# Routing of the experts ahead of the first attention step, and expert operands written on their diagonals

## What was changed

The routing goes first: the gates are computed in one VectorE product, crossed through ScalarE, transposed and merged before the first row maxima, and three quanta are done before step 0. The other 29 stand in step 0 and in those of steps 1 to 34 that don't begin a pair of heads. The operands `hm` and `mq` are cleared once by GpSimd, and VectorE then copies the wanted columns on the diagonal and clears the ones used before. The reciprocal of the softmax sum, which had scaled the gates, scales the merged rows; the core's own half of the gates is scaled later. The diff, cut to its core:

```diff
-STEP_OF = QUANTUM
+FIRST_QUANTA = QUANTA[:3]
+LATER_STEPS = [s for s in range(len(STEPS) - SETS) if s % SETS or not s]
+STEP_OF = dict(zip(QUANTA[len(FIRST_QUANTA):], LATER_STEPS))
...
-GELU_AT = {STEPS[STEP_OF[1, G, 1] + 1]: G for G in range(GROUPS)}
+TURNED_IN = {G: STEPS.index(x) for x, G in TURN_AT.items()}
+GELU_AT = {STEPS[min(STEP_OF[1, G, 1] + 3, TURNED_IN[G] - 1)]: G for G in range(1, GROUPS)}
...
+        def diagonal(first, n):
+            return slice(first, first + (n - 1) * (E + 1) + 1, E + 1)
...
@@ GpSimd
-            pool.memset(own_expert[:, :, :], 0.0).then_inc(const_made, 1)
-            pool.wait_ge(const_made, 3)
-            pool.affine_select(out=own_expert[:, :, :], in_=own_expert[:, :, :], compare_op=ALU.not_equal, fill=1.0,
-                               base=0, pattern=[[1, E], [-1, E]], channel_multiplier=0).then_inc(const_made, 1)
+            pool.memset(mq[:, :, :, :, :], 0.0).then_inc(const_made, 1)
...
-            pool.tensor_tensor(L, L, Ls, ALU.mult).then_inc(masked, 1)
...
+            pool.wait_ge(merged_read, 1)
+            pool.memset(hm[:, :, :, :, :], 0.0).then_inc(hm_cleared, 1)
@@ ScalarE, ahead of the steps
+            act.wait_ge(gates_turned, 1)
+            for u in range(2):
+                op = act.activation(crossed[head(u), :], pM[head(1 - u), 0:NT * E], ACT.Copy, scale=half[head(1 - u), 1:2])
+            op.then_inc(gates_crossed, 1)
...
@@ VectorE
             def turn(G):
                 dve.wait_ge(gh_turned, G + 1)
-                dve.tensor_tensor(hm[:, :, :, :, :].rearrange("p c j e m -> p (c j) e m"),
-                                  pF[:, 0:2 * P128].rearrange("p (a m) -> p a m", m=E).unsqueeze(2).to_broadcast([P128, 8, GE, E]),
-                                  own_expert[:, G * GE:(G + 1) * GE, :].unsqueeze(1).to_broadcast([P128, 8, GE, E]),
-                                  ALU.mult).then_inc(hm_done, 1)
+                rows = hm[:, :, :, :, :].rearrange("p c j e m -> p (c j) (e m)")
+                if G:
+                    dve.memset(rows[:, :, diagonal(GE * (G - 1), GE)], 0.0)
+                else:
+                    dve.wait_ge(hm_cleared, 1)
+                dve.tensor_copy(rows[:, :, diagonal(GE * G, GE)],
+                                pF[:, 0:2 * P128].rearrange("p (a m) -> p a m", m=E)[:, :, GE * G:GE * (G + 1)]).then_inc(hm_done, 1)
 
             def experts_operand(l):
...
-                dve.tensor_tensor(mq[:, l % 2, :, :, :], mT[:, :, :].unsqueeze(2).to_broadcast([P128, KT, 2, E]),
-                                  own_expert[:, 2 * l:2 * l + 2, :].unsqueeze(1).to_broadcast([P128, KT, 2, E]),
-                                  ALU.mult).then_inc(mq_done, 1)
+                rows = mq[:, l % 2, :, :, :].rearrange("p c u m -> p c (u m)")
+                if l >= 2:
+                    dve.memset(rows[:, :, diagonal(2 * (l - 2), 2)], 0.0)
+                dve.tensor_copy(rows[:, :, diagonal(2 * l, 2)], mT[:, :, 2 * l:2 * l + 2]).then_inc(mq_done, 1)
...
+            def gates():
+                dve.wait_ge(ex_done, 1)
+                dve.wait_ge(route, 4)
+                dve.tensor_tensor(W, Lx, Ls, ALU.mult).then_inc(w_ready, 1)
...
@@ TensorE, ahead of the steps
-            warm(28, pO)
+            warm(40, pO)
             turn_input(0)
             turn_input(1)
+            logits(0)
             fill(FIRST_FILLS[0])
-            logits(0)
             logits(1)
-            for f in FIRST_FILLS[1:]:
+            for f in FIRST_FILLS[1:6]:
                 fill(f)
-            pe.wait_ge(mask_made, 2)
-            for x in FIRST_SHARED[:10]:
-                shared(x)
-            pe.wait_ge(cos_done, FIRST_ROPES)
             pe.wait_ge(w_ready, 1)
...
+            fill(FIRST_FILLS[6])
             pe.wait_ge(gates_read, 1)
...
             mm.then_inc(mg_done, 1)
+            fill(FIRST_FILLS[7])
+            pe.wait_ge(mg_kept, 1)
...
+            mm.then_inc(merged, 1)
+            pe.wait_ge(cos_done, FIRST_ROPES)
+            for x in FIRST_SHARED[:2]:
+                shared(x)
+            quantum(FIRST_QUANTA[0], 0)
+            quantum(FIRST_QUANTA[0], 1)
+            for x in FIRST_SHARED[2:4]:
+                shared(x)
+            quantum(FIRST_QUANTA[1], 0)
+            quantum(FIRST_QUANTA[1], 1)
+            for x in FIRST_SHARED[4:]:
+                shared(x)
+            quantum(FIRST_QUANTA[2], 0)
+            quantum(FIRST_QUANTA[2], 1)
```

More of the change, by code:

```diff
@@ L211, in attend @@
         W = L
+        Lx = OT[:, 0:2, :].rearrange("p a q -> p (a q)")
         own_gates = sb("own_gates", [P128, QN])
@@ L228, in attend @@
         mg = hm[:, 0, 2:4, :, :].rearrange("p a b e -> p (a b e)")
+        crossed = hm[:, 1, 0:2, :, :].rearrange("p a b e -> p (a b e)")
         gh = sb("gh", [P128, 2, Q4])
@@ L236, in attend @@
         mask = sb("mask", [P128, BANK], BF16)
-        own_expert = sb("own_expert", [P128, E, E], BF16)
         sel = sb("sel", [P128, QT])
@@ L295, in attend @@
         ex_done = sem("ex_done")
-        masked = sem("masked")
         w_half = sem("w_half")
@@ L301, in attend @@
         gates_read = sem("gates_read")
+        gates_crossed = sem("gates_crossed")
         merged = sem("merged")
         merged_read = sem("merged_read")
+        hm_cleared = sem("hm_cleared")
         quarters_made = sem("quarters_made")
@@ L387, in shared_bank @@
                 return (pM, pO)[SHARED[x] % 2]
-            return pX if x[:2] == ("max", PAIRS - 1) and x[2] >= 3 and x[3] else pM
+            return pM
         def shared_before(x):
@@ L491, in _ @@
             rope(("k", 0, 1))
-            pool.wait_ge(ex_done, 1)
-            pool.tensor_tensor(L, L, Ls, ALU.mult).then_inc(masked, 1)
             pool.wait_ge(again_done, 2)
@@ L512, in _ @@
                 if (P, g) == (0, 1):
-                    pool.wait_ge(w_ready, 1)
-                    pool.tensor_copy(own_gates[:, :].rearrange("p (t r) -> p t r", t=NT), halves(W)[:, :, 0, :]).then_inc(own_kept, 1)
+                    pool.wait_ge(w_half, 1)
+                    pool.tensor_tensor(own_gates[:, :].rearrange("p (t r) -> p t r", t=NT), halves(Lr)[:, :, 0, :],
+                                       halves(Ls)[:, :, 0, :], ALU.add).then_inc(own_kept, 1)
                 if (P, g) == (PAIRS - 1, 0):
@@ L627, in _ @@
             load_weights(("v", 1))
+            scaled_logits(0)
             act.activation(table_use[:, :], one[:, 0:1], ACT.Exp)
+            scaled_logits(1)
+            weights_high(("qk", 1))
+            act.wait_ge(route, 2)
+            act.activation(Lx, L, ACT.Exp, bias=nmax[:, :], accum_out=total[:, :]).then_inc(ex_done, 1)
+            keep_values(("v", 0, 0))
+            keep_values(("v", 0, 6))
+            high(("k", 0, 0))
+            act.wait_ge(w_lo, 3)
+            load_weights(("qk", 2))
+            keep_values(("v", 0, 2))
+            act.wait_ge(gates_turned, 1)
+            for u in range(2):
+                op = act.activation(crossed[head(u), :], pM[head(1 - u), 0:NT * E], ACT.Copy, scale=half[head(1 - u), 1:2])
+            op.then_inc(gates_crossed, 1)
+            again(("k", 0, 0))
+            keep_values(("v", 0, 4))
+            high(("q", 0, 0))
+            again(("q", 0, 0))
+            high(("k", 0, 1))
+            again(("k", 0, 1))
+            act.wait_ge(route, 6)
+            act.wait_ge(w_ready, 1)
+            act.activation(halves(Lr)[:, :, 0, :], halves(W)[:, :, 0, :], ACT.Copy, scale=half_gate[:, 0:1])
+            act.activation(halves(Ls)[:, :, 0, :], halves(W)[:, :, 1, :], ACT.Copy, scale=half_gate[:, 1:2]).then_inc(w_half, 1)
             for h in range(2):
@@ L632, in _ @@
                                ACT.Copy).then_inc(ones_made, 1)
[L633 to L654, removed]
+            act.wait_ge(moe_read, 1)
+            act.activation(gh[:, 0, :], gh[:, 0, :], ACT.Gelu).then_inc(gelu_done, 1)
             for s, (P, g) in enumerate(STEPS):
@@ L662, in _ @@
                         again(f)
[L663 to L666, removed]
                 for f in fills_of(P, g):
@@ L677, in _ @@
                     copy_sums(P - 1)
+                if (P, g) in GELU_AT:
+                    G = GELU_AT[P, g]
+                    act.wait_ge(moe_read, G + 1)
+                    act.activation(gh[:, G % 2, :], gh[:, G % 2, :], ACT.Gelu).then_inc(gelu_done, 1)
                 if (P, g) == (2, 0):
@@ L868, in _ @@
             weights_low(("qk", 0))
-            weights_low(("v", 0))
             dve.wait_ge(gate_hi, 1)
@@ L873, in _ @@
             input_low(1)
+            weights_low(("v", 0))
+            natural_logits(0)
             dve.wait_ge(table_loaded, 32)
             rope(("k", 0, 0))
-            natural_logits(0)
             natural_logits(1)
             largest()
+            choose()
+            gates()
             rope(("q", 0, 0))
-            choose()
+            gate_scale()
+            dve.wait_ge(gates_crossed, 1)
```

(65 more changed lines are left out.)

## The computation

```python
xn = layernorm(x)
# attention: 16 heads of 64
q, k, v = rope(xn @ Wq), rope(xn @ Wk), xn @ Wv
attn = softmax(causal(q @ k.T / 8)) @ v @ Wo + bo
# experts: each of 32 experts picks its 8 strongest tokens in a batch
probs = softmax(xn @ gate_w.T + gate_b, over tokens)
vals, idx = top_k(probs, 8)                 # for each expert
merged = sum_k(xn[idx] * vals)              # one row of 256 for each batch and expert
h = gelu([merged, 1] @ w1)                  # 256 -> 1024, its own w1 for each expert
o = [h, 1] @ w2                             # 1024 -> 256
out[idx] += o * vals
return x + attn + out
```

## Where the time went without the edit

| what | before |
|---|---|
| time, median of 3 runs | 340.41 us |
| time of the profiled execution | 339.7 us |
| its span, slowest core | 337.9 us (cores 332.4 to 337.9) |
| PE busy | 288.8 us, 85% |
| DVE busy | 245.3 us, 73% |
| ACT busy | 165.9 us, 49% |
| POOL busy | 169.6 us, 50% |
| DMA moved | 75.52 MB, mean 224 GB/s |

### Profiler output for the unedited kernel

How to read it: one execution, slowest core, us unless ns; L and a number is a source line. 1 busy time by engine, 2 the same in 40 slices (tenths; PEclk the granted TensorE clock), 3 DMA queues, 4 the chain that set the end, 5 groups by cost and what they waited for, 6 DMA issues and landing times.

```text
span 337.9 us, 6327 instructions; the slowest of 8 cores (332.4 to 337.9 us)
## 1 busy us (share of the span) xinstructions
PE 288.8 (85%) x2332; PEld 192.9 (57%) x2332; DVE 245.3 (73%) x456; ACT 165.9 (49%) x232; POOL 169.6 (50%) x137
## 2 busy tenths in 40 slices
PE   8696399749889988979888978998999979859995
PEld 8685146435545754556556644775466536635883
DVE  2869986664768788895798579768876776783755
ACT  4687604463485157651567148625753645334220
POOL 5137906640745367534833583348533844292760
PEclk9799558896999999999999999999999989996999
DMA  7569202676999999999999999999999991200001
GB/s 207 166 203 301 90 0 65 209 255 201 230 302 297 321 296 288 323 339 344 340 330 280 308 309 301 313 302 312 315 318 300 303 312 42 53 1 2 0 0 64
DMA packets 13422, 75.52 MB, mean 224 GB/s; under 512 B 1744, under 2 KB 2896, under 8 KB 5072
## 3 DMA queue, kind: packets, MB, share of 16 engines
q1 hardware_dynamic: 11232, 70.00, 66.5%
q10 hardware_dynamic: 2160, 5.11, 4.9%
HBM read 74.58 MB, written 0.52 MB: 222 GB/s over the span
## 4 chain that ended last, share of the span: by engine, by line
PE 47%; DVE 26%; DMA 14%; issue 6%; ACT 6%; POOL 1%; ACTq 0%; SPq 0%; DVEq 0%
DMA ring<-in_w 11%; PE pX L1132 11%; PE pM L1084 6%; PE pO L1147 6%; PE pF L1033 6%; DVE K L349 4%; PE pB L1058 4%; PE pF L1021 4%; DMA qk_raw<-in_wqk 2%; PE pA L1058 2%; DVE pM L777 2%; DVE rcp L852 2%; DVE hm L802 2%; DVE Q L794 2%; DVE parts L780 2%
## 5 line engine op out<-in xcount | busy, mean ns | idle before, releaser
L462 POOL TENSOR_TENSOR acc<-acc,PT 128x896 f32<-128x896 f32 (+6 forms) x56 | 77.6, 1386 | 104.4 <-ACT PT L559 102.4
L777 DVE CUSTOM_DVE_ANT_0 pM<-pM,mask 128x256 f32<-128x256 f32 (+1 forms) x58 | 32.6, 563 | 34.3 <-PE pM L1084 34.2
L1084 PE MATMUL pM<-K,Q 128*128 128x256 f32 (+1 forms) x102 | 36.4, 405 | 20.1 <-DVE K L349 7.5
L440 POOL TENSOR_TENSOR swap<-swap,sin 128x512 f32<-128x512 f32 x23 | 29.4, 1277 | 39.3 <-DVE swap L753 39.3
L559 ACT ACTIVATE PT<-pA 128x1024 f32<-128x1024 f32 (+1 forms) x16 | 14.7, 918 | 57.4 <-PE pA L1063 52.6
L1033 PE MATMUL pF<-xT,wqk 128*128 128x512 f32 x132 | 36.2, 410 | 7.5 <-DVE hm L802 7.5
L1084 PEld LDWEIGHTS pM<-K,Q 128*128 128x128 f32 x102 | 18.4, 205 | 32.5 <-issue 20.9
L1132 PE MATMUL pX<-ring,mq 128*32 128x256 f32 x512 | 34.9, 411 | 2.3 <-DMA ring<-in_w 2.2
L559 ACT ACTIVATE PT<-pB 128x1024 f32<-128x1024 f32 (+1 forms) x16 | 14.7, 919 | 44.9 <-PE pB L1063 44.9
L1132 PE MATMUL pX<-ring,hm 128*32 128x256 f32 x512 | 32.5, 395 | 3.4 <-DVE gh L820 2.2
L443 POOL TENSOR_TENSOR rot<-rot,swap 128x512 f32<-128x512 f32 x23 | 32.7, 1420 | 1.8
(11 more groups left out here) (184 smaller groups left out, 525.6 us busy)
## 6 DMA issues: line engine op xcount, KB each, us to landing
ring<-in_w SPq DMA_DIRECT2D x64, 1024.0 KB, 9.7
qk_raw<-in_wqk ACTq DMA_DIRECT2D x7, 256.0 KB, 5.9
v_raw<-in_wv ACTq DMA_DIRECT2D x4, 256.0 KB, 6.6
xn<-in_wo ACTq DMA_DIRECT2D x1, 1024.0 KB, 11.5
xn<-in_xp SPq DMA_DIRECT2D x1, 512.0 KB, 5.9
xn<-in_xp ACTq DMA_DIRECT2D x1, 512.0 KB, 6.0
cos<-in_rot_cos SPq DMA_DIRECT2D x1, 512.0 KB, 7.6
sin<-in_rot_sin SPq DMA_DIRECT2D x1, 512.0 KB, 8.7
```

The source lines that it names most:

```text
L440: pool.tensor_tensor(turned, turned, table(sin, f), ALU.mult).then_inc(sin_done, 1)
L462: pool.tensor_tensor(a, a, exps_of(P, g)[:, :, at:at + tile_width(j)], ALU.add).then_inc(acc_done, 1)
L777: op = dve.tensor_tensor_reduce(scores, scores, mask[:, BANK - w:BANK], -1.0, -USED, ALU.add, ALU.min, dst)
L1084: mm = pe.matmul(bank[:, at:at + w], Q1[:, pair % 2, h, i * P128:(i + 1) * P128], K1[:, pair % 2, h, k0:k0 + w], start=True, stop=True)
```

## On the chip

New time over old: 0.9584, so faster.

The changed kernel takes 325.79 us, the median of four runs, against 340.03 us for the kernel before; the ratio is 0.9584 (95% interval 0.9527 to 0.964). The profiled execution took 325.64 us.

What follows compares the result with a forecast made beforehand. Weight loads were taken to bound 80 to 275 us, other engines' chains the rest. Gains of 6 us (`hm` products), 4 (ring waits, VectorE's lateness) and 5 (start) sum to 15 off 340.4: 325 us, range 312 to 337.

Steps and rivals of the forecast that it cites:

- The weight loads bound the kernel from 80 to 275 us: From 80 to 275 us weight loads set the pace, DMA engines 99% busy at 308 GB/s; earlier quanta would end that.
- The products' term: Eight `hm` products of 1.22 us keep TensorE waiting 7.5 us; copies of 32 columns leave a quarter: 6 us gained.
- The term for ring waits and VectorE's lateness: From 80 to 275 us, a third of the other 12 us of TensorE's idle time goes: 4 us gained.
- The start: From 30 to 80 us quanta fill idle time and lift the clock, but step 0 comes later: net 5 us gained.
- The way to the other side: Row maxima wait for routing, step 0 starts 18 us late, VectorE sets the pace: about 346 us; slower by over 1% at 0.06.
- The end keeps its rate: The end, eight steps without weights in 63 us, keeps its rate but holds fewer such steps; no separate gain given.

## Looking back

### Why the prediction was right in the time, and where its steps were wrong

The forecast was 325 us with 312 to 337 as the range; 325.79 us was measured. The sum came out, but its terms did not. Too little was put down for the operands (6 us; about 8 came) and too much for the loads' waits and the start (9 us; about 6 came from the routing, and not there). That these nearly cancelled was luck.

**The main cause** is the operand `hm` of the experts' second layer. With both operands on their diagonals and nothing else of the change, the kernel before went from 339.7 to 331.5 us (ratio 0.9775), about 8 of the 14 us. With the routing first but both operands still made as products it was 335.45 us (ratio 0.9899). With only `hm` as a product again in the changed kernel it was 336.0 us, beside 340.6 for the kernel before (ratio 0.9829); only there is `hm` told apart from `mq`. VectorE saves about 7.5 us on `hm` (eight products of 1.22 us against copies of 0.21 and seven clearings of 0.09 in the run with the diagonals alone), and this time stood on TensorE's path: the next projection could not enter the bank before `hm` was read out of it, and the work behind it in VectorE's queue came later too (with the diagonals alone TensorE's waits for `hm` fell from 8.5 to 2.4 us between 80 and 275 us, those for the first layer's sums `gh` from 2.2 to 0.8).

**"The weight loads bound the kernel from 80 to 275 us": this step failed.** The DMA engines were 99% busy there, and that was read as the limit. With half of the bytes the kernel before took 337.4 us in place of 339.7 (ratio 0.9927), so the loads cost it about 2.5 us. TensorE's own waits had said so: 3.5 us for weights, 8.5 us for `hm`. A full queue ahead of a ring of four places says that loads are issued as soon as a place is free, not that anyone waits for them: SyncE's queue stood some 170 of those 195 us waiting for TensorE to free a place.

**The products' term, 6 us, was too small.** It was taken from TensorE's wait for `hm` (of which it counted 7.5 of 8.5 us), and this wait did fall by 6.1 us with the diagonals alone; the time fell by about 8, as waits behind it shrank too (that for `gh` by 1.4 us). In the new order of work the diagonals are worth more, 8 us (`hm` alone) to 11 us (both operands), from the ratios 0.9829 and 0.9899 back to 0.9584, and by another way than the forecast's: with both products there, the second of the five steps of most pairs of heads ran at a granted clock of 0.83 in place of 1.00 and took 10.0 in place of 7.5 us, of which the waits are only about 0.75. The kernel before ran at 1.00 from 80 to 275 us. This fits that the two parts together gain more (4.2%) than each by itself (2.3% and 1.0%).

**The term for ring waits and VectorE's lateness, 4 us, did not come.** TensorE's waits other than for `hm` did not shrink from 80 to 275 us; they are 13.8 us in place of 11.0. Those for weights and `gh` went, and those for the softmax and rope work grew. What the routing part gains, about 6 us beside the diagonals (331.5 to 325.8), it gains through four quanta (of two weights each) to a pair of heads in place of five: with a quantum in every step, and three still done ahead of step 0, the time was 334.4 us and nothing was left of it. There the pairs of heads waited 3.7 us for weights, and the last pair ran at a clock of 0.91 in place of 1.00. How the gain divides between the loads and the extra quantum to a pair was not settled. Whether the spread would pay without the early quanta was not tried.

**The start, 5 us gained: not there.** The loads did what was forecast and more: from 30 to 80 us they moved 13.7 MB in place of 6.6 (20 us at 284 and 30 us at 267 GB/s, against 95 and 156), where some 5 MB more had been estimated. The first quantum came at 37.2 us, earlier than the 45 estimated, and the clock from 30 to 50 us rose from 0.59 to 0.87. But step 5 began at 96.9 us against 96.3 before. What was won there is three quanta done by then, 1.93 us of TensorE's work each at its full clock, and it is paid back only as steps without a quantum later.

**The way to the other side**, step 0 some 18 us late behind the routing, was priced far too high: step 0 came 2.6 us late. The routing was through so early that the first row maxima start at 36.3 us in place of 34.0, and two of the three quanta stand between them.

**The end keeps its rate: it did a little better.** The last pair took 31.4 in place of 34.2 us, at a granted clock of 1.00 in place of 0.90, with quanta near it up to 292 us. The 63 us that were given to eight steps without weights hold 13 us of steps with weights too: in the kernel before those eight begin at 288.5 us.

### What to carry to other kernels

Read what the bounding engine waits for before calling a stretch bound by its fullest queue; halving the bytes of each load, with all instructions kept, prices the loads in one run (about 2.5 us here, where the engines were 99% busy). An operand that is zero but for a few columns is best kept cleared, with only those columns written and cleared again: such an instruction cost 1.22 us for 1,024 elements on each partition and 0.18 us for 32, and that counts where the next work waits for the bank that it reads. Work that can fill any step is worth spreading so that no stretch is short of its loads and none is left without it: with all quanta in the first 29 steps the last pair of heads ran at a granted clock of 0.91, with quanta up to step 34 at 1.00.

### What was not expected of the hardware

A few tenths of a microsecond of waiting can cost several times as much in clock. With the products back, waits of 0.73 and 0.63 us close to each other went with a granted clock of 0.83 over the 10 us of that step, in five pairs of six; with the diagonals one wait of 0.57 to 0.74 us in the same place left it at 1.00 in five pairs of six. The two levels are 2.4 and 1.2 GHz; a value between is a mean over the stretch.

These waits alone don't decide it. On one core of the run with `hm` alone as a product, the step had waits of 0.62 and 0.63 us in both of these pairs:

```profile
134.18:144.07 9.89, 8.64 (x69) 5.71 (x67) 7.67 (x14) 4.02 (x6) 2.69 (x3) 0.83 0.64 223
201.74:210.09 8.35, 7.10 (x68) 4.91 (x67) 6.90 (x14) 4.02 (x6) 2.70 (x3) 1.00 0.48 141
```

So the fall costs about 1.5 us, and the waits without it 0.9 (8.35 against 7.45 us with the diagonals). And the kernel before had a step (144.8 to 154.4 us) with waits of 0.62, 0.41 and 1.26 us at 1.00. What makes the clock fall in one pair and not in the next is not shown here. The Trainium skill ("TensorE: Matmul & The Clock Gate", What's actually happening) has the lower level as the default state that activity releases. The traces agree in the large: in the kernel before the clock was 0.59 from 30 to 50 us, where TensorE was busy 10.8 of 20 us, and 1.00 from 80 to 275 us, where it was busy 175.5 of 195.

A copy of 4 numbers on each partition took 1.24 us where others took 0.16. In the timeline of the changed kernel it ends with an instruction of GpSimd:

```profile
53.01 1.28 POOL L452 TENSOR_TENSOR rot<-rot,swap 128x512 f32<-128x512 f32 x1
53.07 1.24 DVE L826 COPY mq<-mT 128x4 f32<-128x4 f32 x1 [0.94 <-issue]
```

Both end at 54.3 us: the small copy stood behind GpSimd's product. Of the 16 such copies eight took 0.5 us or more, and all eight end 0.02 to 0.03 us behind an instruction of GpSimd. The Trainium skill ("SBUF — State Buffer", SBUF: two separate sides) describes the port pair that VectorE and GpSimd share as a lock held for a whole instruction, and these rows agree. So the diagonals of `mq` saved less than the count of elements (4 in place of 128) promises: the median of its 16 copies is 0.34 us in the changed kernel, against 0.64 with the products back.
